# Gate and up of a dense FFN as three float32r products instead of one float32 product

### Which function is being tuned?

```python
def _L1_ffn_ref(x, w_gate, w_up, w_down):          # x (4, 256, 256), w_gate, w_up (256, 1024), w_down (1024, 256)
    h = jax.nn.silu(jnp.einsum('bsh,hi->bsi', x, w_gate)) * jnp.einsum('bsh,hi->bsi', x, w_up)
    h_sparse = _sparsify_2to4(h)                   # of each four neighbours in i, the two largest in magnitude stay
    return jnp.einsum('bsi,ih->bsh', h_sparse, w_down)
...
    x = x + jnp.tanh(g_xattn[1]) * _L1_xattn_ref(_layernorm(x, axis=-1), ctx_2048, ctx_2048, ...)
    x = x + jnp.tanh(g_ffn[1]) * _L1_ffn_ref(_layernorm(x, axis=-1), ...)
```

### What was edited?

Gate and up weights are split into a high part (float32r) and a low part (the rest), by VectorE: one half of a weight matrix behind each batch of the attention, the last at step 9 of the last batch. The normalized tokens are split as well: ScalarE copies the transposed tile from its bank as the high part, VectorE subtracts that from the bank for the low part, and only then the bank is free. Each product becomes high x high, high x low and low x high. The transposes of the last four tiles move to the bank that the residual of the attention uses (`tok1`); the last of them goes between the gate and the up piece of pair 7. The comparison results move to the place of `qst`, and the sparsifying steps are cut otherwise: four updates of the win counts become two, and the four maskings of a block are done in one step.

```diff
+LATE_LOW = {3: 4, 4: 5, 6: 6}
+SPLIT_AT = 9
...
             def half_piece(stage, g, j):
...
                 for t in range(KT):
-                    ins = mm(dst, w[:, t, c:c + P], xT[:, t, us], t == 0, t == KT - 1)
+                    mm(dst, high[t][:, c], x_high[:, t, us], t == 0, False)
+                    mm(dst, high[t][:, c], x_low[:, t, us], False, False)
+                    ins = mm(dst, low[:, t, c], x_high[:, t, us], False, t == KT - 1)
                 ready(ins, stage)
...
             pe.wait_ge(sem("ln3_taken"), UNIT_TILES)
+            pe.wait_ge(sem("w_split"), 4 * KT)
             loaded(pe, "f", 3)
             for n in range(8):
...
+                if n == 7:
+                    ln_turn(3, TILES - 1, "tok1")
+                half_piece("fu", n // 4, n % 4)
...
-                if n in LATE_NORM_STEPS:
-                    ln_turn(3, UNIT_TILES + LATE_NORM_STEPS.index(n), "turn1")
+                if n in LATE_NORM_STEPS[:3]:
+                    ln_turn(3, UNIT_TILES + LATE_NORM_STEPS.index(n), "tok1")
...
@@ scalar, ln_turn
+                if layer == 3:
+                    act.activation(x_high[:, :, tile_cols(tile)], src, ACT.Copy).then_inc(sem("x_high_made"), 1)
...
@@ vector
+            def norm_low(k):
+                src = filled(dve, "ln3", k)[:, 0:DIM].rearrange("p (t n) -> p t n", t=KT)
+                dve.wait_ge(sem("x_high_made"), k + 1)
+                taken(dve.tensor_tensor(out=x_low[:, :, tile_cols(k)], in0=src, in1=x_high[:, :, tile_cols(k)].bitcast(F32),
+                                        op=ALU.subtract), "ln3")
+
+            def split_weights(i):
+                stage, t = (("fg", 0), ("fg", 1), ("fu", 0), ("fu", 1))[i]
+                high, low, raw = halves[stage]
+                if i == 0:
+                    loaded(dve, "f", 3)
+                dve.tensor_copy(high[t], raw[:, t, :]).then_inc(sem("w_split"), 1)
+                dve.wait_ge(sem("w_split"), 2 * i + 1)
+                dve.tensor_tensor(out=low[:, t, :], in0=raw[:, t, :], in1=high[t].bitcast(F32), op=ALU.subtract)\
+                   .then_inc(sem("w_split"), 1)
...
+                    if b == BATCH - 1 and n - 1 in NORM_STEPS:
+                        norm_low(NORM_STEPS.index(n - 1))
...
+                    if n == (SPLIT_AT if b == BATCH - 1 else 23):
+                        split_weights(b)
...
@@ sparsify
-                    dve.tensor_tensor(out=wins[:, 0, :], in0=wins[:, 0, :], in1=cmp3[:, :], op=ALU.add)\
+                    dve.tensor_tensor(out=wins[:, 0:4:3, :], in0=wins[:, 0:4:3, :],
+                                      in1=cmp3[:, :].unsqueeze(1).to_broadcast([P, 2, UNIT]), op=ALU.add)\
                        .then_inc(sem("wins"), 1)
-                    dve.tensor_tensor(out=wins[:, 1, :], in0=wins[:, 1, :], in1=cmp1[:, 0, :], op=ALU.subtract)\
-                       .then_inc(sem("wins"), 1)
-                    dve.tensor_tensor(out=wins[:, 2, :], in0=wins[:, 2, :], in1=cmp1[:, 1, :], op=ALU.subtract)\
-                       .then_inc(sem("wins"), 1)
-                    dve.tensor_tensor(out=wins[:, 3, :], in0=wins[:, 3, :], in1=cmp3[:, :], op=ALU.add)\
+                    dve.tensor_tensor(out=wins[:, 1:3, :], in0=wins[:, 1:3, :], in1=cmp1[:, 0:2, :], op=ALU.subtract)\
                        .then_inc(sem("wins"), 1)
                 else:
-                    if step == 2:
-                        dve.wait_ge(sem("wins"), 7 * g + 7)
-                    for j in (2 * step - 4, 2 * step - 3):
+                    dve.wait_ge(sem("wins"), 5 * g + 5)
+                    for j in range(4):
...
@@ the pairs on VectorE
+                    if i == 7:
+                        norm_low(TILES - 1)
...
+                    if i in LATE_LOW:
+                        norm_low(LATE_LOW[i])
                     if g >= 1:
                         sparsify(g - 1, j)
```

More of the change, by code:

```diff
@@ L175, in build_program @@
         avT = (prod, amat[:, :, :])
-        cmps = ctxT[:, :, :].rearrange("p t n -> p (t n)").bitcast(BF16).rearrange("p (c n) -> p c n", n=UNIT)
+        gate_low = sb_over("gate_low", [P, KT, FFN_I], F32R, "e_gu")
+        up_low = sb_over("up_low", [P, KT, FFN_I], F32R, "e_gu", 4 * KT * FFN_I)
+        gate_high = sb_over("gate_high", [P, KT, FFN_I], F32R, "ctxT")
+        up_high = (sb_over("up_high0", [P, FFN_I], F32R, "e_gu", 8 * KT * FFN_I), sb_over("up_high1", [P, FFN_I], F32R, "sT"))
+        x_high = sb_over("x_high", [P, KT, TOKENS], F32R, "xT")
+        x_low = sb_over("x_low", [P, KT, TOKENS], F32R, "qhi")
+        halves = {"fg": ([gate_high[:, t, :] for t in range(KT)], gate_low, f_gate),
+                  "fu": ([up_high[t][:, :] for t in range(KT)], up_low, f_up)}
+        cmps = sb_over("cmps", [P, 6, UNIT], BF16, "qst")
         cmp1, cmp2, cmp3 = cmps[:, 0:3, :], cmps[:, 3:5, :], cmps[:, 5, :]
@@ L621, in _, with half_piece @@
                             scores(b + 2, n)
-            def half_piece(stage, w, g, j):
+            def half_piece(stage, g, j):
                 u, blk = divmod(g, FFN_BLOCKS)
                 us = slice(u * UNIT, (u + 1) * UNIT)
-                c = j * 2 * P + blk * P
+                c = slice(j * 2 * P + blk * P, j * 2 * P + blk * P + P)
+                high, low, _ = halves[stage]
                 dst = acquire(pe, stage, 4 * g + j, "wide")
                 for t in range(KT):
-                    ins = mm(dst, w[:, t, c:c + P], xT[:, t, us], t == 0, t == KT - 1)
+                    mm(dst, high[t][:, c], x_high[:, t, us], t == 0, False)
+                    mm(dst, high[t][:, c], x_low[:, t, us], False, False)
+                    ins = mm(dst, low[:, t, c], x_high[:, t, us], False, t == KT - 1)
                 ready(ins, stage)
             def gate_up(g, j):
-                half_piece("fg", f_gate, g, j)
-                half_piece("fu", f_up, g, j)
+                half_piece("fg", g, j)
+                half_piece("fu", g, j)
             def down(k, kind):
@@ L644, in _ @@
             pe.wait_ge(sem("ln3_taken"), UNIT_TILES)
+            pe.wait_ge(sem("w_split"), 4 * KT)
             loaded(pe, "f", 3)
             for n in range(8):
-                half_piece("fg", f_gate, n // 4, n % 4)
+                half_piece("fg", n // 4, n % 4)
                 if 2 * n < 12:
                     finish(BATCH - 1, 2 * n)
-                half_piece("fu", f_up, n // 4, n % 4)
+                if n == 7:
+                    ln_turn(3, TILES - 1, "tok1")
+                half_piece("fu", n // 4, n % 4)
                 if 2 * n < 12:
                     finish(BATCH - 1, 2 * n + 1)
-                if n in LATE_NORM_STEPS:
-                    ln_turn(3, UNIT_TILES + LATE_NORM_STEPS.index(n), "turn1")
+                if n in LATE_NORM_STEPS[:3]:
+                    ln_turn(3, UNIT_TILES + LATE_NORM_STEPS.index(n), "tok1")
             pe.wait_ge(sem("ln3_taken"), TILES)
@@ L829, in ln_turn @@
             def ln_turn(layer, k):
-                src = filled(act, f"ln{layer}", k)
+                src = filled(act, f"ln{layer}", k)[:, 0:DIM].rearrange("p (t n) -> p t n", t=KT)
                 tile = HALF_ORDER[k] if layer == 1 else k
-                taken(act.activation(xT[:, :, tile_cols(tile)], src[:, 0:DIM].rearrange("p (t n) -> p t n", t=KT), ACT.Copy),
-                      f"ln{layer}")
+                if layer == 3:
+                    act.activation(x_high[:, :, tile_cols(tile)], src, ACT.Copy).then_inc(sem("x_high_made"), 1)
+                else:
+                    taken(act.activation(xT[:, :, tile_cols(tile)], src, ACT.Copy), f"ln{layer}")
             src = filled(act, "gram", 0)[:, 0:2 * P].rearrange("p (h n) -> p h n", h=2)
@@ L1403, in sparsify @@
                        .then_inc(sem("compared"), 1)
+                elif step == 1:
                     dve.tensor_tensor(out=cmp2[:, :, :], in0=m[:, 0:2, :], in1=m[:, 2:4, :], op=ALU.is_ge)\
@@ L1407, in sparsify @@
                        .then_inc(sem("compared"), 1)
-                elif step == 1:
+                elif step == 2:
                     dve.wait_ge(sem("compared"), 3 * g + 3)
@@ L1416, in sparsify @@
                        .then_inc(sem("wins"), 1)
-                    dve.wait_ge(sem("wins"), 7 * g + 3)
-                    dve.tensor_tensor(out=wins[:, 0, :], in0=wins[:, 0, :], in1=cmp3[:, :], op=ALU.add)\
+                    dve.wait_ge(sem("wins"), 5 * g + 3)
+                    dve.tensor_tensor(out=wins[:, 0:4:3, :], in0=wins[:, 0:4:3, :],
+                                      in1=cmp3[:, :].unsqueeze(1).to_broadcast([P, 2, UNIT]), op=ALU.add)\
                        .then_inc(sem("wins"), 1)
-                    dve.tensor_tensor(out=wins[:, 1, :], in0=wins[:, 1, :], in1=cmp1[:, 0, :], op=ALU.subtract)\
-                       .then_inc(sem("wins"), 1)
-                    dve.tensor_tensor(out=wins[:, 2, :], in0=wins[:, 2, :], in1=cmp1[:, 1, :], op=ALU.subtract)\
-                       .then_inc(sem("wins"), 1)
```

(7 more changed lines are left out.)

### What does the profiler show before the change?

The page is one execution under the profiler, slowest core; times in us unless marked ns, Lnnn a source line. Parts: engine busy times, 40 slices in busy tenths (PEclk is TensorE's granted clock), DMA queues, the critical chain, the costliest instruction groups (busy, mean ns, idle before and its releaser), DMA issues.

```text
span 374.8 us, 4935 instructions
## 1 busy us (share of the span) xinstructions
PE 337.2 (90%) x1581; PEld 211.1 (56%) x1590; DVE 241.2 (64%) x564; ACT 161.3 (43%) x333; POOL 101.9 (27%) x154
## 2 busy tenths in 40 slices
PE   2999886498999998999899999989899889999997
PEld 1494666386888745555545645643534444445885
DVE  4358884873545549899948984982433458778911
ACT  2433472434333223147766666875863233333000
POOL 7302664460000275502341234432550001000000
PEclk9999998559999989999999999999999999999999
DMA  7998000026111214600000000000000000000011
GB/s 207 374 422 241 1 16 2 28 84 212 43 46 56 71 56 138 256 0 9 0 9 0 1 2 7 3 0 9 0 0 3 0 0 0 0 2 0 29 44 42
DMA packets 14026, 22.57 MB, mean 60 GB/s; under 512 B 2049, under 2 KB 11393, under 8 KB 13186
## 3 DMA queue, kind: packets, MB, share of 16 engines
q1 hardware_dynamic: 13234, 20.16, 15.7%
q0 software_dynamic: 768, 2.10, 1.8%
HBM read 15.96 MB, written 6.03 MB: 59 GB/s over the span
## 4 chain that ended last, share of the span: by engine, by line
PE 65%; DVE 19%; ACT 6%; issue 4%; POOL 2%; DMA 2%; SPq 1%; DVEq 0%; ACTq 0%; POOLq 0%
PE bank L260 46%; DVE mx L1302 6%; PE bank L480 5%; PE bank L448 4%; PE bank L379 3%; ACT region L978 3%; DVE stats L1048 2%; PE bank L451 2%; PE bank L276 2%; PE bank L270 2%; ACT s_high L938 1%; DVE x_sb L1088 1%; DMA x_sb<-in_x_dram 1%; POOL rstd L751 1%; PE bank L495 1%
## 5 line engine op out<-in xcount | busy, mean ns | idle before, releaser
L978 ACT ACTIVATE region<-bank,padcol 128x512 f32<-128x512 f32 x96 | 62.4, 695 | 18.1 <-PE bank L260 17.3
L1302 DVE TENSOR_REDUCE mx<-bank 128x2 f32<-128x512 f32 (+1 forms) x96 | 61.0, 685 | 9.9 <-remote 4.9
L260 PE MATMUL bank<-xT,e_gu 128*128 128x512 f32 x128 | 57.6, 594 | 0.5 <-ACT xT L832 0.5
L815 POOL TENSOR_SCALAR_AFFINE_SELECT region<-region 128x1024 f32<-128x1024 f32 x32 | 35.0, 1094 | 81.5 <-ACT region L978 81.4
L260 PE MATMUL bank<-qst,kblk 128*128 128x512 f32 x96 | 46.0, 489 | 0.8 <-DMA qst<-nmT 0.3
L448 PE MATMUL bank<-kblk,qst 128*128 128x512 f32 x96 | 43.5, 470 | 1.5 <-DVE mx L1302 1.1
L260 PEld LDWEIGHTS bank<-xT,e_gu 128*128 128x128 f32 x128 | 23.3, 190 | 25.1 <-issue 24.3
L747 POOL TENSOR_SCALAR veps<-mv 128x1 f32<-128x1 f32 x40 | 11.2, 279 | 63.6 <-DVE mv L1050 63.6
L451 PE MATMUL bank<-causb,identb 128*128 128x256 bf16 (+1 forms) x90 | 28.3, 314 | 0.0
L260 PE MATMUL bank<-e_down,region 128*128 128x256 f32 x128 | 27.8, 379 | 0.0
L1088 DVE SCALAR_TENSOR_TENSOR x_sb<-bank,tg,x_sb 128x256 f32<-128x256 f32 x24 | 11.6, 484 | 25.0 <-PE bank L260 24.9
(11 more groups left out here) (179 smaller groups left out, 644.2 us busy)
## 6 DMA issues: line engine op xcount, KB each, us to landing
e_gu<-in_e_gu_dram SPq DMA_DIRECT2D x2, 1408.0 KB, 12.2
x_sorted<-zero SPq DMA_DIRECT2D x1, 1920.0 KB, 9.4
y_sorted<-region SPq DMA_DIRECT2D x15, 128.0 KB, 1.7
x_sb<-in_x_dram SPq DMA_DIRECT2D x4, 256.0 KB, 4.4
ctxT<-in_ctxT_dram SPq DMA_DIRECT2D x2, 512.0 KB, 6.7
e_down<-in_e_down_dram SPq DMA_DIRECT2D x1, 1024.0 KB, 14.4
region<-x_sorted SPq DMA_DIRECT2D x1, 1024.0 KB, 7.5
e_gu<-in_f_gate_dram SPq DMA_DIRECT2D x1, 1024.0 KB, 4.8
```

The costliest lines, as they stand in the source:

```text
L260: return pe.matmul(dst, lhsT, rhs, start=first, stop=last)
L815: pool.affine_select(out=block, in_=block, compare_op=ALU.is_ge, fill=0.0, base=0, pattern=[[0, 2], [0, PER_GROUP], [1, P]], channel_multi ...
L978: taken(act.activation(dst, src.rearrange("p (h n) -> p h n", n=SEQ - mt * P), ACT.Exp, bias=padcol[:, key:key + 1], scale=float(HD) ** -0 ...
L1302: taken(dve.reduce_max(mx[:, b % 2, nt, quads, q, hg], src, AX), "sa")
```

### How fast was the old version?

| What | Value |
|---|---|
| Time, median of 3 runs | 375.36 us (374.71 to 375.99) |
| The profiled execution's own time | 376.61 us |
| Its span in the profile | 374.8 us |
| TensorE (PE) busy | 337.2 us, 90% of the span |
| VectorE (DVE) busy | 241.2 us, 64% |
| ScalarE (ACT) busy | 161.3 us, 43% |
| GpSimd (POOL) busy | 101.9 us, 27% |

### Faster or slower?

Change in run time: -3.0%.

The changed kernel takes 364.55 us (median of 4 runs, 363.89 to 365.15) against 375.68 us of the kernel before (median of 4 runs, with one run beside the changed kernel added to the three of the table). The ratio is 0.970, 95% interval 0.9677 to 0.9723: 11.1 us less.

A forecast was written before the change was run, and what follows sets the result against it. The prediction took TensorE to set the pace in the last quarter, with VectorE becoming an equal limit: 375.4 - 12.8 + 3 + 1 = 366.6 us, range 363.5 to 370.0.

The forecast's parts named there:

- two losses: Taken off TensorE's saving: 3 us in the gate and up stage, and 1 us for the weight splits.
- The saving of 12.8 us on TensorE: Gate and up stage: 64 float32 products of 0.90 us each become three float32r products of 0.70 us together, 12.8 us less.
- The 3 us taken off for VectorE and the bank chain: Gate and up stage: VectorE becomes an equal limit and late transposes with low parts chain over one bank; 3 us lost.
- the merged win counts: Sparsifying steps on VectorE: fewer, larger win count updates give back under 1 us.
- The loss of 1 us ahead of the stage: Weight splits, eight VectorE passes of 8 us in all, mostly at batch boundaries where VectorE is little busy, cost 1 us.
- The last block's maskings: Tail: the last block's four mask steps, now after the third residual, fit just about into the first four down tiles.

### Why was the prediction right, and where its terms were off?

The forecast was 366.6 us with a range of 363.5 to 370.0, by TensorE's saving on the path less two losses. The kernel took 364.55 us. The main cause is as forecast: TensorE paces the gate and up stage, and there three float32r products of 512 columns take 0.70 us where one float32 product took 0.86 us. With the three products put back to one float32 product, and all else of the change kept, the kernel took 374.35 us, 9.6 us more by the ratios, of a total gain of 11.1 us. Three of its sizes were off, and the range was met in part by luck: the saving on TensorE came out 2.6 us smaller than forecast and the loss in the stage 4.3 us smaller, so that the two errors largely cancelled.

**The saving of 12.8 us on TensorE was too large: 10.2 us.** The forecast took 0.90 us for a float32 product, the busy time of the group divided by 64. That busy time also counts the full length of the last record of each run of products (0.59 us, against 0.43 us to the next start), under which the next instruction has long begun: 15 runs of 0.17 us, the 2.6 us between 57.6 and 64 x 0.86 = 55.0. The starts of the records are 0.43 us apart, two to a product: 0.86 us. The forecast for the new product, 0.70 us scaled from the expert stage's 352 columns, was exact: the starts are 0.233 us apart. The Trainium skill's page "FP8 and Floating Point Precision", section "TensorE Precision Notes", says that true FP32 takes four passes through the array. The Trainium skill's page "TensorE: Matmul & The Clock Gate", section "Wait — 56ns, not 53.3ns?", gives 215.7 ns for 512 columns back to back at 2.4 GHz. By both, a float32 product is an estimated 4 x 0.2157 = 0.86 us, and the trace agrees. Three products at that distance would be an estimated 0.65 us; here a float32r product, with a weight load of 0.19 us for each, took 0.233 us and three took 0.70 us, and the measurement decides.

**The 3 us taken off for VectorE and the bank chain weren't lost: the stage gained another 1.3 us beyond the products.** The forecast took VectorE for an equal limit and the late transposes with their low parts for a new chain over one bank. That VectorE would become nearly an equal limit was right: it is busy 9.04 and 9.69 of 10 us in the second half of the stage, and with one of the three products left out, 14.9 us less on TensorE, the kernel gained only 4.0 us. TensorE then waited 4.7 us for a residual, and about 2.3 us more went to the lower clock behind that wait. But nearly equal is not beyond: TensorE runs ahead of VectorE over six banks, and from 310 us on it has no gap. And the bank move, read as a new chain, took more waits away than it made. Before, two late transposes waited 0.94 us each behind the attention's own transposes; now there are 1.1 us and 0.2 us for low parts. With the late transposes back on the old bank, and the last one back behind pair 7, the stage took 2.2 us more, 2.1 of them in waits of both kinds. The new sparsifying steps keep the rest small: with the steps of the kernel before, the last transpose waited 2.09 us for the low part ahead of it, the granted clock halved behind it, and the kernel took 2.4 us more. The forecast had counted the merged win counts alone, as under 1 us, and neither the order of the steps nor the clock.

**The loss of 1 us ahead of the stage was 0.66 us, but from another part.** The changed kernel's profiled execution was 1.28 us ahead of the other before any changed instruction ran, and 0.62 us ahead when the stage began. The forecast laid such a loss to the weight splits. By the traces they cost almost nothing, because VectorE waits where they stand; no run left them out. The timeline of VectorE in the changed kernel at the first boundary:

```profile
191.47 0.68 DVE L1351 CAST gate_high<-e_gu 128x1024 fp32r<-128x1024 f32 x1
192.19 2.00 DVE L1353 TENSOR_TENSOR gate_low<-e_gu,gate_high 128x1024 fp32r<-128x1024 f32 x1
194.50 1.29 DVE L1322 TENSOR_REDUCE mx<-bank 128x4 f32<-128x512 f32 x2 [0.31 <-PE bank L462]
```

Before, the same row maxima had an idle time of 2.94 us ahead of them; 0.31 us is left, and nothing behind them moved: the copy at the second boundary is 1.25 us ahead of before (222.88 and 224.13), as the one at the first was 1.28 us ahead. At the last boundary the lead is 1.27 us still (255.17 and 256.44, a residual), and behind all four splits it is 1.28 us (266.13 and 267.41, the next residual). It is 1.15 us at the first norm transpose of the last batch and 0.62 us when the stage begins. Between these lies the chain of waits, in order of time (start us, duration us), of the kernel before:

```profile
269.03 0.43 PE bank L270 x2
269.48 0.39 ACT xT L832
...
272.46 0.28 ACT xT L832
...
272.78 0.44 PE bank L270 x2
```

and of the changed kernel:

```profile
267.88 0.42 PE bank L281 x2
268.33 0.39 ACT x_high L851
...
270.26 0.43 DVE x_low L1342
270.74 0.46 PE bank L281 x2
...
271.70 0.44 DVE x_low L1342
272.18 0.44 PE bank L281 x2
```

From the first to the last of these transposes it was 3.75 us and is now 4.30 us. The bank is free only when VectorE has taken the low part behind ScalarE's high part, and that 0.43 us stands in the chain, twice in these lines. This makes 0.55 of the 0.66 us. That the low parts cause it is read from the two traces; no run took them away alone.

**The tail held, with hardly any slack.** The last block's maskings were said to fit just about into the first four down tiles. The timeline of VectorE in the changed kernel:

```profile
343.11 0.47 DVE L1108 SCALAR_TENSOR_TENSOR x_sb<-bank,tg,x_sb 128x256 f32<-128x256 f32 x1
343.51 2.48 DVE L1471 SCALAR_TENSOR_TENSOR region<-amat,region 128x512 f32<-128x512 bf16 x4
```

The maskings end at 345.99 us, and the weight loads of the fifth down tile start at 346.05 us after an idle time of 0.32 us for them; the tail, from the first down product to the end, is 0.17 us longer than before.

### What carries over to other kernels?

A float32 product on a path that TensorE paces is worth cutting into three float32r products if the split can be paid elsewhere: here 0.16 us is saved for each 512 columns, and the weight splits went into VectorE's idle time, at the batch boundaries and in the last batch. Size such a saving by the distance of starts in a dense stretch, not by a group's busy time. Count what the next engine has left as well: here VectorE had so little that another 14.9 us off TensorE gave 4.0 us, with the lower clock behind the new wait as part of the reason. Where one bank passes through three engines, look at who else waits on the bank, and place the op that frees it ahead of long work in its engine's program; here the late one cost its own wait of 2.09 us, and behind it the granted clock fell and cost another 1.5 us.

### What did the runs show of the hardware that was not expected?

With the sparsifying steps of the kernel before, the granted clock fell to 0.50 (1.2 GHz) some 1.4 us after TensorE resumed from a wait of 2.09 us in an otherwise full stage, and stayed there for some 3 us; the starts of 512-column products were 0.43 us apart in place of 0.233. In the changed kernel a wait of 1.11 us at about the same place left it at 1.00, and so did a wait of 1.54 us with the late transposes back on the old bank, and waits of 1.56 and 1.57 us with one of the three products left out. In this last kernel it was 0.57 in the last 2 us of a wait of 4.7 us and 0.50 behind it.

The same split pass took different times at each batch boundary: the conversion of 128x1024 values 0.68, 1.09 and 0.66 us, the subtraction 2.00, 1.64 and 1.23 us; inside the last batch they took 0.68 and 2.06 us. What slowed them was not examined.

Long before the change acts, the two profiled executions differ by 1.28 us. The granted clock between 130 and 135 us is one of the differences: 0.66 before and 1.00 after, in the same program there. In the profiled executions of the four other kernels it was below 1.00 there as well (0.66 to 0.80), and at the copy ahead of the first weight split the six executions lie up to 3.0 us apart. So a stage is best read by its own start and end.
